# Key contexts of the first 24 node tiles summed during the first phase of a graph layer, and expert weight splits moved by one pair

## What was changed

The keys and values of the first 24 tiles (`KEPT`) are read back during tiles 24 to 48, two tiles with each pair. The maximum of the keys of the first 24 tiles (`kmb1`) is made when tile 23 is done, and these tiles are shifted by it; TensorE makes their context in `bank[2]`, and DVE adds it to a sum in SBUF (`kept`). Behind the first phase only the other 25 tiles are read back, in four groups (`GROUPS`); the kept sum is multiplied by the exponential of the difference of the two maxima (`fade`) and added. The four expert splits move from pair 1, slots 0, 1, 4 and 5, to pair 0, slots 2, 3, 5 and 6; the query weights are finished in slots 4 to 7 of pair 0 instead of behind slot 7. ScalarE waits for the faded sum (which lies in the place of a chunk's raw weights) ahead of the second chunk's load.

```diff
+    KEPT = K2
+    REST = NT - KEPT
+    GROUPS = -(-REST // 7)
...
+                sk = sb("sk", [P, 2, KVW], F32, early)
...
+        kept = rs[:, 3584:3584 + CC * VW]
...
@@ SyncE, in stores
                 sp.dma_start(kv_d[bass.ds(k, 1)].rearrange("a p f -> (a p) f"), kvs[b][:]).then_inc(kv_st[b], 16)
+                if late_tile(k) and b == 0 and not at(k, NT - 1):
+                    load_kept(k, i)
...
+            def load_kept(k, i):
+                if isinstance(k, int):
+                    for b in range(2):
+                        sp.wait_ge(kv_st[b], 16 * KEPT // 2)
+                    sp.wait_ge(k1_pe, 2)
+                else:
+                    sp.wait_ge(ctx1_mm, early_pair(k, i))
+                for h in range(2):
+                    sp.dma_start(sk[:, h, :], kv_d[bass.ds(2 * early_pair(k, i) + h, 1)].rearrange("a p f -> (a p) f")
+                                 ).then_inc(sk_in[h], 16)
...
-            load_slots(0)
+            sp.wait_ge(ctx1_mm, KEPT // 2)
             sp.wait_ge(kv_st[0], 16 * (NP + 1))
             sp.wait_ge(kv_st[1], 16 * NP)
-            with sp.Fori(1, NT // SLOTS) as i:
-                load_slots(i)
+            for g in range(GROUPS):
+                for n, k in enumerate(group(g)):
+                    if g:
+                        sp.wait_ge(ctx_mm, SLOTS * (g - 1) + n + 1)
+                    sp.dma_start(slot[:, n, :], kv_d[k]).then_inc(kv_in[n], 16)
...
@@ ScalarE, at the end of tile_act
                 table_out(k, 6)
+                if late_tile(k) and b == 1:
+                    exps_kept(k, i)
+
+            def exps_kept(k, i):
+                for h in range(2):
+                    act.wait_ge(k1_shift, 2 * early_pair(k, i) + h + 1)
+                    act.activation(sk[:, h, 0:C], sk[:, h, 0:C], ACT.Exp).then_inc(k1_exp, 1)
...
             load_chunk(4)
+            act.wait_ge(k1_dve, 5)
+            act.activation(fade, fade, ACT.Exp).then_inc(k1_exp, 1)
+            act.wait_ge(k1_dve, 6)
             load_chunk(5)
...
-                if isinstance(i, int) and (i, s) == (0, 7):
+                if isinstance(i, int) and (i, s) == (0, 6):
                     query_high()
...
@@ VectorE, in tile_dve
                 dve.wait_ge(hg_mm, k + 1)
+                if late_tile(k) and b == 0 and not at(k, K2):
+                    dve.wait_ge(ctx1_add, early_pair(k, i))
+                    dve.tensor_tensor(kept, kept, bank[2][:, P:P + CC * VW], ALU.add).then_inc(ctx1_add, 1)
...
                     early_add(k, i, b, 3)
+                if late_tile(k) and b == 1:
+                    for h in range(2):
+                        dve.wait_ge(sk_in[h], 16 * early_pair(k, i) + 16)
+                        if isinstance(k, int) and h == 0:
+                            dve.wait_ge(k1_dve, 4)
+                        dve.tensor_tensor(sk[:, h, 0:C], sk[:, h, 0:C], kmb1, ALU.subtract).then_inc(k1_shift, 1)
                 table_out(k, 7)
...
+            dve.tensor_tensor(fade, kcol1, kcol, ALU.subtract).then_inc(k1_dve, 1)
...
+            def shifts(g):
+                for n in range(len(group(g))):
+                    dve.wait_ge(kv_in[n], 16 * g + 16)
+                    dve.tensor_tensor(slot[:, n, 0:C], slot[:, n, 0:C], dg[:], ALU.subtract).then_inc(k_shift, 1)
+                if g == 0:
+                    fade_kept()
+
+            def fade_kept():
+
+                dve.wait_ge(k1_exp, KEPT + 1)
+                dve.wait_ge(ctx1_add, KEPT // 2 + 1)
+                for c in range(CC):
+                    ch.inc(dve.tensor_scalar(kmax[:, c * P:(c + 1) * P], kept3[:, c, 0:P], fade[:, c:c + 1], None,
+                                             ALU.mult))
+                ch.link(dve, dve.tensor_tensor(kden.unsqueeze(2), kept3[:, :, P:VW], fade.unsqueeze(2), ALU.mult))
+                dve.sem_inc(k1_dve, 1)
...
-                    if i == 1 and s in SPLITS:
+                    if i == 0 and s in SPLITS:
                         split_lo(4 + SPLITS.index(s))
...
+                if isinstance(i, int) and (i, s) == (0, 4):
+                    finish_context()
                 if isinstance(i, int) and (i, s) == (0, 7):
-                    finish_context()
+                    query_low()
...
@@ TensorE
+            def contexts_kept(k, i):
+                n = early_pair(k, i)
+                pe.wait_ge(k1_exp, 2 * n)
+                pe.wait_ge(ctx1_add, n)
+                for c in range(CC):
+                    for h in range(2):
+                        mm = pe.matmul(bank[2][:, P + c * VW:P + (c + 1) * VW], sk[:, h, c * P:(c + 1) * P],
+                                       sk[:, h, C + c * VW:C + (c + 1) * VW], start=(h == 0), stop=(h == 1))
+                mm.then_inc(ctx1_mm, 1)
...
                 three(bank[1][:], lambda a, c: xt[b][:, a, c, :], lambda h, c: wkvg[:, h, c, 0:2 * C]).then_inc(kv_mm, 1)
                 if not isinstance(k, int) or k > 0:
                     pe.wait_ge(hgt_cp, k)
+                if late_tile(k) and b == 0 and not at(k, K2):
+                    contexts_kept(k, i)
+                if at(k, K2):
+                    pe.wait_ge(k1_dve, 1 + CC)
+                    pe.matmul(bank[7][:, 0:C], ones[:], dg1, start=True, stop=True).then_inc(k1_pe, 1)
...
-SPLITS = (0, 1, 4, 5)
+SPLITS = (2, 3, 5, 6)
```

More of the change, by code:

```diff
@@ L83, in gps_layer @@
     CW = 32
-    assert N * EPT == E and NT == 2 * NP + 1 and NT % SLOTS == 0 and CC == 2
+    assert N * EPT == E and NT == 2 * NP + 1 and GROUPS <= 4 and CC == 2 and KEPT == 2 * (NP - K2 // 2)
     assert -(-E // P) + SHIFT <= (4 * NP + TAIL_GROUPS // 2) * EB == ET and 4 * EB * P == RING * C
@@ L207, in gps_layer @@
         mask, dsl = rs[:, 0:ET], rs[:, ET:2 * ET]
+        kept = rs[:, 3584:3584 + CC * VW]
+        kept3 = kept.rearrange("p (c w) -> p c w", c=CC)
+        kmb1 = lnbb[:].rearrange("p c n -> p (c n)")
+        dg1 = sk[:, 1, 0:C]
+        kcol1, fade, kden = small[:, 44:46], small[:, 46:48], small[:, 48:50]
         ring_a = rs[:, 0:ROWS * EARLY * C].rearrange("p (j c) -> p j c", c=C)
@@ L347, in gps_layer @@
                                                   "ld", "x", "init"))
+        k1_pe, k1_dve, k1_shift, k1_exp, ctx1_mm, ctx1_add = (
+            sem("kept_" + n) for n in ("pe", "dve", "shift", "exp", "mm", "add"))
+        sk_in = [sem(f"sk_in{b}") for b in range(2)]
         k_shift_diag = sem("k_shift_diag")
@@ L411, in copied, with at, early_pair, group @@
             return (tbl_dve if j % 2 else tbl_act), 4 * k + j // 2 + 1
+        def at(k, n):
+            return isinstance(k, int) and k == n
+        def early_pair(k, i):
+            return (k - K2) // 2 if isinstance(k, int) else i - K2 // 2
+        def group(g):
+            return range(KEPT + SLOTS * g, min(KEPT + SLOTS * (g + 1), NT))
         def early_rows(k):
@@ L468, in stores @@
                         sp.dma_start(hg_d[bass.ds(k, 1)].rearrange("a p f -> (a p) f"), halves(hgt[b][:])).then_inc(hg_st[b], 16)
+            def load_kept(k, i):
[8 more added lines that the diff above has]
+                                 ).then_inc(sk_in[h], 16)
             table_rows = table.rearrange("(k p r) c -> p k (r c)", p=P, r=R)
-            for k in range(K2):
+            for k in range(K2 + 2):
                 stores(k, k // 2, k % 2)
-            with sp.Fori(K2 // 2, NP) as i:
+            with sp.Fori(K2 // 2 + 1, NP) as i:
                 stores(2 * i, i, 0)
                 stores(2 * i + 1, i, 1)
[L477 to L482, removed]
             sp.wait_ge(proj_lo, 1)
             stores(NT - 1, NP, 0)
-            sp.wait_ge(kv_st[0], 16 * SLOTS)
-            sp.wait_ge(kv_st[1], 16 * SLOTS)
             sp.wait_ge(sum_a, ER)
-            load_slots(0)
+            sp.wait_ge(ctx1_mm, KEPT // 2)
             sp.wait_ge(kv_st[0], 16 * (NP + 1))
             sp.wait_ge(kv_st[1], 16 * NP)
-            with sp.Fori(1, NT // SLOTS) as i:
-                load_slots(i)
+            for g in range(GROUPS):
[3 more added lines that the diff above has]
+                    sp.dma_start(slot[:, n, :], kv_d[k]).then_inc(kv_in[n], 16)
             first_phase_over(sp)
@@ L860, in _, with exps @@
             tile_act(NT - 1, NP, 0, None, early_rows(NT - 1))
[L863 to L866, removed]
+            def exps(g):
+                for n in range(len(group(g))):
+                    act.wait_ge(k_shift, SLOTS * g + n + 1)
+                    act.activation(slot[:, n, 0:C], slot[:, n, 0:C], ACT.Exp).then_inc(k_exp, 1)
             def beside(i, s):
-                if i == 0 and s < NT // SLOTS:
+                if i == 0 and s < GROUPS:
                     exps(s)
[L872 to L877, removed]
+                if i == 0 and s in SPLITS:
+                    n = 4 + SPLITS.index(s)
+                    split_hi(n)
+                    if n < 6:
                         act.wait_ge(w_lo, n + 1)
                         load_chunk(n + 2)
-                    if s == 6:
```

(52 more changed lines are left out.)

## The computation

```python
xn = _layernorm(x)
# relations: one 256x256 weight for each of 16 edge types
transformed = jnp.einsum('ni,rio->rno', h, weight)
out = jax.ops.segment_sum(transformed[rel_type, src] * norm, dst, num_segments=h.shape[0])
# linear attention, 8 heads of 32
k = jax.nn.softmax(k, axis=1)                         # over all nodes
context = jnp.einsum('bnhd,bnhv->bhdv', k, v)
out = jnp.einsum('bnhd,bhdv->bnhv', q, context).reshape(b, n, c)
return out * gate @ Wproj + bproj
# experts
h = jax.nn.gelu(tokens @ w1[e] + b1[e], approximate=False)
y = h @ w2[e] + b2[e]
out = out + combine[:, e:e + 1] * y
```

## The kernel as it stood

| what | value |
|---|---|
| time, median of 3 runs | 1817.83 us (1809.76 to 1818.0) |
| the profiled execution's own time | 1817.56 us |
| its span in the profile | 1816.1 us |
| TensorE busy | 1684.4 us, 93% |
| VectorE busy | 1358.7 us, 75% |
| ScalarE busy | 964.8 us, 53% |
| GpSimd busy | 1016.4 us, 56% |
| TensorE's share of the chain that ended last | 81% |

### One profiled run, no edit

The page is one execution under the profiler, slowest core; times in us unless marked ns, Lnnn a source line. Parts: engine busy times, 40 slices in busy tenths (PEclk is TensorE's granted clock), DMA queues, the critical chain, the costliest instruction groups (busy, mean ns, idle before and its releaser), DMA issues.

```text
span 1816.1 us, 39166 instructions
## 1 busy us (share of the span) xinstructions
PE 1684.4 (93%) x10756; PEld 1503.6 (83%) x10756; DVE 1358.7 (75%) x3412; ACT 964.8 (53%) x2219; POOL 1016.4 (56%) x1132
## 2 busy tenths in 40 slices
PE   3999999999999989997659999999999999999998
PEld 2788888877777877776549999999999999999998
DVE  5777564366766776775568888888888888888885
ACT  3444222244444444443456676666667666766664
POOL 2223321477777776773256666666666666666630
PEclk9999999999999999998869999999999999999999
DMA  6566555577777767778733333333333333333320
GB/s 205 191 223 235 219 223 212 199 233 227 225 229 221 229 217 235 230 221 269 260 119 97 101 98 97 100 108 95 101 92 107 95 101 110 93 101 93 106 60 15
DMA packets 127080, 290.23 MB, mean 160 GB/s; under 512 B 21319, under 2 KB 49004, under 8 KB 127026
## 3 DMA queue, kind: packets, MB, share of 16 engines
q1 hardware_dynamic: 78258, 169.98, 25.4%
q0 software_dynamic: 40032, 110.39, 22.6%
q10 hardware_dynamic: 8736, 9.20, 1.6%
HBM read 150.57 MB, written 138.92 MB: 159 GB/s over the span
## 4 chain that ended last, share of the span: by engine, by line
PE 81%; issue 6%; DVE 6%; ACT 2%; DMA 2%; ACTq 1%; DVEq 1%; another core or an unknown queue 1%; POOL 0%; SPq 0%; POOLq 0%
PE bank L1563 66%; PE bank L1685 4%; PE bank L1603 2%; PE bank L1686 2%; PE bank L1604 2%; DMA slot<-kv_d 1%; PE bank L1658 1%; ACTq L747 1%; DVE ml L1359 1%; DVE xtp L1399 1%; DVE sel L1345 1%; PE bank L1735 1%; PE bank L1723 1%; DVE wreg L1046 1%
## 5 line engine op out<-in xcount | busy, mean ns | idle before, releaser
L713 POOL DMA_INDIRECT stg<-table,idxcur x495 | 521.5, 1053 | 334.3 <-PE bank L1686 176.6
L1563 PE MATMUL bank<-wreg,xt 128*128 128x512 f32 x2352 | 592.2, 404 | 6.5 <-issue 6.4
L1563 PEld LDWEIGHTS bank<-wreg,xt 128*128 128x128 f32 x2352 | 442.2, 193 | 106.6 <-issue 10.8
L613 POOL DMA_INDIRECT raw<-table,idxa x297 | 319.2, 1075 | 120.4 <-issue 80.2
L1563 PE MATMUL bank<-tt,wreg 128*128 128x256 f32 (+1 forms) x2400 | 322.7, 284 | 0.5 <-DVE tt L1425 0.3
L1563 PE MATMUL bank<-wreg,ht 128*128 128x256 f32 x2352 | 316.9, 283 | 0.4 <-issue 0.2
L1563 PEld LDWEIGHTS bank<-tt,wreg 128*128 128x128 f32 x2400 | 297.7, 189 | 8.5 <-issue 7.8
L1563 PEld LDWEIGHTS bank<-wreg,ht 128*128 128x128 f32 x2352 | 295.2, 188 | 0.7 <-DVE ht L1475 0.4
L1084 DVE COPY stg<-bank 128x512 f32<-128x512 f32 x196 | 133.6, 686 | 139.2 <-PE bank L1563 112.0
L1359 DVE SCALAR_TENSOR_TENSOR ml<-stg,nrm,mh 128x256 fp32r<-128x256 f32 x495 | 213.6, 478 | 28.8 <-ACT mh L903 22.3
L959 ACT ACTIVATE raw<-bank,cols 128x256 f32<-128x256 f32 (+1 forms) x400 | 164.5, 462 | 126.0 <-PE bank L1563 115.4
(11 more groups left out here) (203 smaller groups left out, 2105.8 us busy)
## 6 DMA issues: line engine op xcount, KB each, us to landing
table<-stg SPq DMA_DIRECT2D x196, 512.0 KB
kv_d<-kvs SPq DMA_DIRECT2D x49, 257.0 KB
slot<-kv_d SPq DMA_DIRECT2D x49, 257.0 KB
xt_d<-xt SPq DMA_DIRECT2D x49, 256.0 KB
xtp<-xt_d SPq DMA_DIRECT2D x24, 512.0 KB
stg<-table,idxcur POOLq DMA_INDIRECT x495
xres<-in_x POOLq DMA_DIRECT2D x24, 256.0 KB, 4.1
out_x<-xres SPq DMA_DIRECT2D x24, 256.0 KB
```

The costliest lines, as they stand in the source:

```text
L613: pool.indirect_dma_start(ring_a[:, r * EARLY + j, :], None, table[0:LIMIT, :], bass.IndirectOffsetOnAxis(ap=idxa[:, at:at + 1], axis=0)). ...
L713: pool.indirect_dma_start(stg[:, (s % 4) * SUP + j, :], None, table, bass.IndirectOffsetOnAxis(ap=idxcur[:, at:at + 1], axis=0)).then_inc( ...
L1563: mm = pe.matmul(dst, stat(a, c), mov(b, c), start=(n == 0), stop=(n == 3 * chunks - 1))
```

## Measured

Run time stayed within half a per cent, up by 0.36%.

The changed kernel takes 1825.92 us (median of 42 runs, 1806.62 to 1838.5), the kernel before 1817.45 us (42 runs, 1806.98 to 1825.52). The ratio is 1.0036, with a 95% interval of 1.002 to 1.0053: slower by 6.5 us by the ratio, a small but clear loss. (The ratio compares fast runs alone; six runs of the changed kernel, all above 1834 us, count as slow, which is why the ratio of the medians, 1.0047, is higher.) The profiled execution took 1827.26 us, with a span of 1825.8 us (before: 1816.1 us).

A forecast was written before the change was run, and what follows sets the result against it. The prediction took TensorE to set the pace until 838 us, with reloading, shifts, exponentials and products of seven groups behind it. From 1818 us, plus 17 us cost, minus 29 us gain, it forecast 1806 us, range 1788 to 1824.

The forecast's parts named there:

- a cost of 17 us in the first phase: Up to 838 us, added products 11 us, setup about 1.5 us and waits for exponentials 4 us: about 17 us.
- a gain of 29 us behind it: Behind 838 us, 20 us from fewer reloaded tiles and 9 us from moved splits and earlier query weights.
- Until 838 us TensorE waits for no other engine: First phase: TensorE sets the pace, its products holding 95% of the chain between 700 and 735 us.
- The cost: twelve pairs with eight records each: Late tiles: 96 added product records at 0.11 us each, 11 us; at most 0.16 us each, 16 us.
- Waits for late exponentials, 4 us: First phase: 4 us allowed for waits on the two exponentials that ScalarE now does between evictions.
- The setup, 1.5 us: The transposes, the diagonal product and the wait at tile 24 add about 1.5 us.
- Contexts behind the first phase 20 us shorter: Behind 838 us, four groups instead of seven save 28 us; later first exponentials and shared loads lose 8.
- 9 us more by the splits and the query weights: Splits, 7.3 us on pair 1's chain, lie beside loads in pair 0; query weights come earlier: 9 us saved.
- The warning: In every pair, exponentials about 2 us late and products at 0.16 us give about 1831 us; chance of slower 0.18.

## Looking back

### Why the prediction was wrong

The forecast was 1806 us: a cost of 17 us in the first phase and a gain of 29 us behind it. The kernel took 1825.92 us, slower by a ratio of 1.0036. **The main cause: the summing of 24 tiles in the first phase costs TensorE more than the shorter transition gives back.** With that work left out and the transition as changed, the kernel took 1807.29 us, a ratio of 0.9948 to the kernel before; with it 1.0036. So the work costs 0.0088 of 1817 us, 16 us (about 5 either way), and without it the gain is 9.5 us. In single traces both are larger, 25.7 us lost in the first phase against 19.1 us won behind it, with much the same balance.

- *Until 838 us TensorE waits for no other engine.* This was read from 35 us of the trace, and is not true of the whole stretch: between 400 and 836 us TensorE waited 28.2 us in the kernel before, in part for the messages of the early edges. So added waits can take the place of old ones, as most of them did.
- *The cost: twelve pairs with eight records each (matmul instructions in the trace), 11 us.* With the products left out and every wait kept, the ratio fell to 0.9985: they cost 9 us, about 5 either way. The price of 0.11 us for a record was right where TensorE had not just waited: with the products a tile later eight took 0.89 us. In the changed kernel itself the twelve groups took 18.2 us, because each follows a wait: the group at 606.65 us took 1.16 us at a granted clock of 1.00, the group at 409.97 us 2.09 us at 0.50, the lower of its two levels (1.2 GHz).
- *Waits for late exponentials, 4 us.* They are 31.6 us by name over the twelve pairs, but take the place of other waits; all waits of TensorE from 355 us to the end of the first phase grew by 7.1 us, from 31.1 to 38.2. What lateness costs was measured by moving the products a whole tile later, with all their work kept: ratio 1.0004, about 6 us better (1 to 11 by the intervals). The mechanism was right and its size nearly so. The table load is not alone in making them late: with a plain copy in place of the exponential the wait was still 26.9 us, since there VectorE's subtraction came late too.
- *The setup, 1.5 us.* The wait for the diagonal ahead of tile 24 was 1.7 us in the changed kernel and 3.7 us in the one without the kept tiles.
- *Contexts behind the first phase 20 us shorter.* Right: 68.2 us became 48.0 us.
- *9 us more by the splits and the query weights.* This step failed. The transition from the last context to the first expert product was 42.1 us and is 43.2 us. The prediction took 7.3 us of splits off the chain of pair 1 and said that in pair 0 they lie beside waits. They don't: ScalarE and VectorE work in order, and in pair 0 a split stood ahead of the last exponentials and two stood behind the context. With the splits back in pair 1 the contexts ended 5.4 us sooner behind the first phase, pair 1 took 7 us longer, and the time was the same (1825.09 us). There GpSimd's gathers, about 1.25 us from one to the next, held 37% of the chain, and only the last of the four splits stood on it.
- *The rest of the gain.* The traces have 19 us of gain behind the first phase, the timed runs without the kept tiles 9.5 us (0.9948, 0.9927 to 0.9969). In that kernel's trace 4.1 us are lost again in the last tile of the first phase, to a message that came 3.1 us late, and 3.7 us in the later stages. Whether these belong to the change or are scatter wasn't settled; the later stages scatter by some 5 us between single traces.

So the step that failed is the gain of 29 us: 19 us in the trace, because the 9 us of the splits came to nothing, and 9.5 us in the timed runs. Against the cost of 16 us that the timed runs show, this alone turns the sign. In the single trace the cost is above its forecast as well, 25.7 us for 17, by the products at 18.2 us and 7.1 us of longer waits; which of the two figures is nearer to the usual execution is open. The warning, exponentials late by 2 us in each pair and 1831 us, named the right wait (2.6 us on average), but its 1831 us lie near the result by luck: it adds all these waits, where other waits went, and keeps the gain of 29 us, which is not there.

### What to carry to other kernels

Work that is moved from a stage that waits into a stage that one engine nearly fills costs much of its length there (here 16 us for a forecast of 17); compare it with what the waiting stage gives back, and count that from the chain, stage by stage, with all engines that pace it (here GpSimd's gathers) rather than from the length of the instructions moved. An instruction that is on the chain in one place may be on it in the next place too: ask what stands behind it in its engine's order. When a product depends on a chain over three other engines, put it a whole tile behind that chain; that move left the work as it was and was worth about 6 us of 1817 here.

### What the runs showed of the hardware

- Named waits don't add up to lost time: between 400 and 836 us 28.1 us of one wait replaced nearly all of 28.2 us of small ones, and taking the one away brought 27.6 us of small ones back, for a gain of about 6 us.
- A long stop costs behind itself too. Behind a stop of 3.5 us twelve relation products took 4.78 us instead of 2.79 us, with a granted clock of 0.83 in that window of 20 us and 1.00 in the one before it; eight kept products took 2.09 us at a granted clock of 0.50 (1.2 GHz) and 0.89 us where TensorE had not just stopped.
- Loading the table of Exp where that of Gelu was in use takes ScalarE 1.283 us, each of twelve times in the first phase (line L860 of the changed kernel):

```profile
L860 ACT ACT_TABLE_LOAD  x12: 1283/1283/1283, 407.7 to 843.2; - x12
```

The Trainium skill ("ScalarE: Activation LUTs", section "What ACT_TABLE_LOAD costs") gives about 1283 ns for the load, the same for every set, and about 2.66 us for a whole switch, with a drain. The trace agrees on the load to the nanosecond, and shows no drain beside it: the eviction ahead of the last load ends at 843.18 us, the load runs from 843.19, and the exponential starts at 844.48. The rule in its section "Table sets: the hidden batching unit", to batch activations by set, would have taken loads out of the pairs; the run with copies in place of exponentials, which loads no table for them, showed a wait of 26.9 us, hardly shorter, because ScalarE's operand came late as well.
